# Copying two spread PSUM rows to SBUF on ScalarE at beat 54, in a token tower of 32 images

**Profiler page.** How to read it: one execution, slowest core, us unless ns; L and a number is a source line. 1 busy time by engine, 2 the same in 40 slices (tenths; PEclk the granted TensorE clock), 3 DMA queues, 4 the chain that set the end, 5 groups by cost and what they waited for, 6 DMA issues and landing times.

```text
span 8444.3 us, 128971 instructions
## 1 busy us (share of the span) xinstructions
PE 7410.8 (88%) x44631; PEld 4512.5 (53%) x44631; DVE 5668.8 (67%) x10828; ACT 3950.7 (47%) x5076; POOL 1129.1 (13%) x951
## 2 busy tenths in 40 slices
PE   6995788899888888888998888888889989888887
PEld 6994455555555555455555555555445555555554
DVE  1004577767777777777777777777777777777777
ACT  0001255555454555555555444555555554544554
POOL 2222111101111111111110111111111010111111
PEclk9886699989998898889989998898899998998998
DMA  3331111111111111111111111111111111111111
GB/s 85 90 91 30 30 37 28 36 34 37 31 30 37 29 32 37 37 37 28 34 37 37 28 33 37 27 34 37 37 31 34 34 37 35 30 33 37 27 34 36
DMA packets 259665, 316.89 MB, mean 38 GB/s; under 512 B 32657, under 2 KB 246906, under 8 KB 258852
## 3 DMA queue, kind: packets, MB, share of 16 engines
q1 hardware_dynamic: 258852, 306.76, 15.2%
HBM read 193.24 MB, written 131.91 MB: 39 GB/s over the span
## 4 chain that ended last, share of the span: by engine, by line
PE 55%; DVE 19%; issue 8%; ACT 8%; POOL 1%; DVEq 0%; DMA 0%; ACTq 0%; SPq 0%; PEld 0%; POOLq 0%; PEldq 0%
PE PS L1739 17%; PE PS L1982 12%; PE PS L1748 8%; PE PS L1927 7%; ACT big L1236 4%; DVE smax L1667 3%; DVE decays L1327 3%; PE PS L1762 2%; PE PS L1836 2%; PE PS L1985 2%; DVE decays L1326 1%; DVE gated L1335 1%; DVE gated L1334 1%; PE PS L1866 1%; PE PS L1906 1%
## 5 line engine op out<-in xcount | busy, mean ns | idle before, releaser
L1667 DVE TENSOR_REDUCE smax<-PS 128x1 f32<-128x732 f32 (+1 forms) x2338 | 2110.4, 913 | 1082.9 <-PE PS L1985 876.4
L1236 ACT ACTIVATE big<-PS 128x732 f32<-128x732 f32 (+1 forms) x2304 | 1784.9, 778 | 2248.4 <-PE PS L1985 1464.3
L1982 PE MATMUL PS<-big 96*128 96x366 bf16 (+3 forms) x9284 | 2324.0, 349 | 533.0 <-DVE smax L1667 318.5
L1982 PEld LDWEIGHTS PS<-big 96*128 96x128 bf16 (+3 forms) x9284 | 869.3, 110 | 1818.3 <-DVE smax L1667 529.9
L1985 PE MATMUL PS<-negbig,identb 128*128 128x128 bf16 (+4 forms) x5416 | 1201.3, 223 | 0.0
L1927 PE MATMUL PS<-big,V 128*17 128x366 f32 (+1 forms) x9248 | 1056.5, 536 | 97.2 <-issue 72.2
L1985 PEld LDWEIGHTS PS<-negbig,identb 128*128 128x128 bf16 (+1 forms) x5416 | 590.8, 109 | 199.6 <-issue 64.6
L972 POOL TENSOR_SCALAR V<-Vn 128x384 f32<-128x384 f32 x98 | 95.2, 972 | 3904.6 <-ACT Vn L1139 3494.7
L1739 PE MATMUL PS<-xTE,w_in 96*128 96x366 f32 x1632 | 558.0, 489 | 24.2 <-DVE x L1361 11.2
L1739 PEld LDWEIGHTS PS<-xTE,w_in 96*128 96x128 f32 x1632 | 314.5, 198 | 229.0 <-issue 22.0
L1739 PE MATMUL PS<-xTY,w 96*128 96x366 f32 x1056 | 404.9, 507 | 8.5 <-ACT hotT L1154 8.5
(11 more groups left out here) (264 smaller groups left out, 10854.3 us busy)
## 6 DMA issues: line engine op xcount, KB each, us to landing
big<-scr_qk SPq DMA_DIRECT2D x1188, 91.5 KB, 3.3
scr_qk<-decays SPq DMA_DIRECT2D x132, 411.8 KB, 3.4
big<-in_x SPq DMA_DIRECT2D x34, 588.0 KB
scr_h<-hY SPq DMA_DIRECT2D x33, 576.0 KB, 2.8
hX<-scr_h SPq DMA_DIRECT2D x32, 576.0 KB, 3.7
scr_emb<-scr_tok SPq DMA_DIRECT2D x32, 546.8 KB
inner<-scr_emb SPq DMA_DIRECT2D x34, 480.0 KB
out<-hX SPq DMA_DIRECT2D x33, 480.0 KB
```

The source lines that it names most:

```text
L1236: a.activation(halves(PT[0:w, GH * (n % 2) + hh, :]), pv.wide(job, w), ACT.Exp).then_inc(pv.free(job), 1)
L1667: v.tensor_reduce(smax[0:w, hd, j:j + 1], pv.wide(job, w), AX.XY, ALU.max).then_inc(pv.free(job), 1)
L1982: ins = t.matmul(pv.slot(job)[0:w, c, 0:CW], lhsT=left[0:n_rows, 128 * j:128 * j + w], rhs=right[0:n_rows, c0:c0 + CW], start=True, stop=l ...
```

**Old kernel.**

| what | us |
|---|---|
| time, median of 3 (8427.99 to 8443.08) | 8431.28 |
| profiled execution, its own time | 8446.32 |
| its span | 8444.3 |
| busy: TensorE / VectorE / ScalarE / GpSimd | 7410.8 / 5668.8 / 3950.7 / 1129.1 |
| the pass around 4000 to 4233: VectorE busy | 169.51 of 233.00 |
| in it, 4160 to 4188: TensorE / VectorE / ScalarE busy | 27.09 / 24.45 / 18.87 of 28.00 |
| in it, 4188 to 4200: TensorE / VectorE / ScalarE busy | 8.71 / 10.28 / 7.59 of 12.00 |
| in it, 4200 to 4207: the same | 5.13 / 6.71 / 2.71 of 7.00 |
| VectorE idle before L1361, then L1374, for the matmul of L1800 (whole span) | 14.1 (24 times), 3.1 (4 times) |

**Reference program.**

```python
delta = softplus(dt_i @ w_dt + b_dt)
log_dA = clip(delta[..., None] * A, LOG_EPS, EXP_CLAMP); dA = exp(log_dA)
dBu = delta[..., None] * B_ssm[:, :, None, :] * u[..., None]
log_R = cumsum(log(clip(dA, 1e-07)), axis=1); R = exp(minimum(log_R, EXP_CLAMP))
S = cumsum(dBu * exp(minimum(-log_R, EXP_CLAMP)), axis=1)
y_ssm = einsum('bln,bldn->bld', C_ssm, R * S) + u * D_param
```

**Patch.** The tensor table has B15 and C15 at beat 54, directly ahead of the two products of that beat. ScalarE gets two jobs at beat 54, behind decay1 and decay2, which copy both slots into a new SBUF tile and free them. VectorE waits for these copies and reads the tile. To make room, `ones` is one column, broadcast to 128, and `hotT` lies in a part of `inner`.

```diff
-             (48, "Cc", ["Cc"]), (48, "Bc", ["Bc"]), (56, "B15", ["B15"]), (61, "C15", ["C15"]),
+             (48, "Cc", ["Cc"]), (48, "Bc", ["Bc"]), (54, "B15", ["B15"]), (54, "C15", ["C15"]),
...
-             (54, "decay2"), (55, "e15"), (70, "tail")]
+             (54, "decay2"), (54, "B15"), (54, "C15"), (55, "e15"), (70, "tail")]
...
-        ones = sb("ones", [128, 128])
+        ones = sb("ones", [128, 1])
...
+        bc15 = sb("bc15", [128, 2, NG * LS])
...
-        hotT = sb("hotT", [2 * E, TW], BF16)
+        hotT = inner[0:2 * E, 0:TW // 2].bitcast(BF16)
...
+                for k, job in enumerate(("B15", "C15")):
+                    yield job
+                    a.wait_ge(pv.full(job), pv.filled(job))
+                    a.activation(bc15[:, k, :], pv.slot(job)[:, 0, 0:NG * LS], ACT.Copy).then_inc(pv.free(job), 1)
                 yield "e15"
...
-                v.wait_ge(pv.full("B15"), pv.filled("B15"))
-                B15 = pv.slot("B15")[:, 0, 0:NG * LS].rearrange("p (n t) -> p n t", t=LS)
+                taken("B15")
+                B15 = bc15[:, 0, :].rearrange("p (n t) -> p n t", t=LS)
...
-                ins.then_inc(pv.free("B15"), 1)
-                taken("B15")
+                link(ins)
...
-                    t.matmul(pv.slot(job)[:, 0, 0:NG * LS], lhsT=ones[0:KD, 0:128], rhs=bd, start=True, stop=True) \
+                    t.matmul(pv.slot(job)[:, 0, 0:NG * LS], lhsT=ones[0:KD, 0:1].to_broadcast([KD, 128]), rhs=bd, start=True, stop=True) \
```

More of the change, by code:

```diff
@@ L183 @@
     logits_ready=1, exp_ready=1, hot_ready=1, x3_ready=6, selfprod_ready=2, rest_ready=4, parts2_ready=4, split_ready=4,
-    y1_links=33, y2_links=7, y1_pool_links=6, y2_pool_links=1, q_parts_out=32, k_parts_out=32, stack_in=192, h_out=16,
+    y1_links=35, y2_links=7, y1_pool_links=6, y2_pool_links=1, q_parts_out=32, k_parts_out=32, stack_in=192, h_out=16,
     shift_ready=3, shift_out=48, shift_in=48, self_exp=3, last_exp=1, pv_done=18, pv_taken=3, v_copied=3, ao_ready=3, m_links=30,
@@ L1370, in y1_vector @@
                 yield "e15c"
-                v.wait_ge(pv.full("C15"), pv.filled("C15"))
-                C15 = pv.slot("C15")[:, 0, 0:NG * LS].rearrange("p (n t) -> p n t", t=LS)
+                taken("C15")
+                C15 = bc15[:, 1, :].rearrange("p (n t) -> p n t", t=LS)
                 for m in range(ND):
                     ins = v.tensor_tensor(by_state(x15[:, :])[:, m], by_state(s15[:, :])[:, m], C15, ALU.mult)
-                ins.then_inc(pv.free("C15"), 1)
-                taken("C15")
+                link(ins)
                 yield "e15d"
```

**Estimate beforehand.** VectorE was taken to bound the kernel from beat 54 to the main scans. Per pass +2.5 - 1.45 - 0.95 gave about +0.1 to +0.2 us, over 32 passes +3 to +6 us: 8436 us, range 8390 to 8480.

**After the run.** New time over old: 1.0122, so slower.

The changed kernel took 8537.96 us (median of 4, 8531.89 to 8544.65); the kernel before, measured with it, 8437.18 us (median of 4). The ratio is 1.0122, 95% interval 1.0105 to 1.0138: about 1.2% slower. The profiled execution took 8544.65 us, its span is 8542.6 us.

What follows compares the result with a forecast made beforehand.

Steps and rivals of the forecast that it cites:

- VectorE sets the pace from beat 54 to the main scans: From beat 54 to the main scans VectorE is busy 10.28 of 12 us, then 6.71 of 7; waits chain through it.
- At beat 54 the maximum of VectorE comes 2.5 us late: At beat 54 S needs B15's slot, freed only behind both decay jobs; VectorE's maximum loses some 2.5 us a pass.
- About 1.45 us of it return at once: The product at L1563, started 2.5 us later, runs without GpSimd beside it and is 1.4 to 1.5 us shorter.
- About 0.95 us of VectorE's idle time return: With both slots gone from VectorE's later stretch, most of its 0.92 us wait returns: 0.9 to 1.0 us a pass.
- the sum of the three steps: Per pass, +2.5 for the late maximum, -1.45 for the faster product, -0.95 for idle time: about +0.1 to +0.2 us.
- The three products of B15 and of C15 stay on VectorE, so the change can only give back VectorE's idle time: From beat 54 to the main scans, VectorE keeps these products, so only its idle time there can be won.
- The strongest way to the slower side: GpSimd's product slips too or L1563 stays slow: 1.55 us a pass, 8481 us; chance of slower by over 0.2%: 0.33.

**Why the prediction was wrong.**

The forecast was 8436 us, no change; measured were 8537.96 us against 8437.18, 1.2% slower, outside the range of 8390 to 8480.

**VectorE sets the pace from beat 54 to the main scans: right.** Between the reductions and the mix matmuls both kernels take 26.98 us a pass, and what VectorE gains or loses ahead of that arrives at the mix matmuls (the output projection behind the main scans).

**At beat 54 the maximum of VectorE comes 2.5 us late, as its PSUM slot is freed behind ScalarE's decay jobs: right.** Its wait grew from 0.53 to 2.93 us on average, and it starts 2.4 us later in the pass.

**About 1.45 us of it return at once, as a VectorE product no longer meets GpSimd: right.** It took 0.48 us instead of 1.98, and over the span this product's group fell from 93.6 to 46.7 us.

**About 0.95 us of VectorE's idle time return: right, and too small.** From the B15 products to the next scan a pass takes 5.40 us instead of 6.47. Averaged over 31 passes, the way from the first scan of the 15 states up to the C15 products is 0.96 us shorter (25.03 to 24.07), where the sum of the three steps had said 0.1 to 0.2 longer. That sum was read from one pass. In that pass the way took 24.05 us, and 24.33 in the same pass of the changed kernel, close to the sum; but it was among the shorter ones. The stretch ahead of the B15 products took 13.27 us in it and 13.85 on average, since in 24 other passes VectorE waited for the B15 matmul, 14.1 us in all. The profile before had this wait, and the sum left it out.

**"The three products of B15 and of C15 stay on VectorE, so the change can only give back VectorE's idle time": this step failed.** It took the products' duration to be the same from SBUF as from PSUM. The C15 products run beside a pair of GpSimd products on SBUF. With one operand in PSUM they took 1.57 us a pass (sum of the three, averaged over 31 passes); with both in SBUF they take 4.18, and their group rose from 47.8 to 131.6 us. This is the main cause of the 1.2%. With B15 moved alone and C15 read from PSUM as before, the kernel took 8439.64 us, against 8429.32 for the kernel before. With nothing but the C15 operand read from SBUF (and the new layout), the kernel before rose from 8429.32 to 8518.58 us. The layout alone cost 19.6 us on another chip, so some 70 of these 89 us belong to the operand, an estimate. With GpSimd's pair held back until the C15 products were done, they took 1.58 us again; the kernel still took 8508.02 us, as the pair then fell on the first main scan (2.35 us on average for 1.68) and the two operations behind it, 1.93 us a pass in all.

The Trainium skill, "SBUF — State Buffer", section "Who interferes with whom", says that a VectorE instruction with two SBUF inputs contends with a GpSimd instruction that reads SBUF, and one with at most one SBUF input does not, outside the two-port modes. The traces agree: of the C15 products, those with one operand in PSUM never took over 531 ns beside GpSimd, those with two in SBUF up to 2136. The row for it stood in the profile before: the product that took 1.98 us beside GpSimd, and whose slowness was counted as time to win back, had two SBUF operands; the C15 products beside the same GpSimd line had not.

**Two smaller costs were not in the sum.** The layout: with the layout alone changed, the kernel before took 8443.99 us against 8424.36, 19.6 us more. The traces show it ahead of the loop: in all five with this layout the first C15 product starts 13 to 20 us later than in the one trace of the kernel before. And the clock: from the first mix matmul to the first sum of their result it took 6.25 us on average instead of 5.35, about 28 us over 31 passes. In one pass the granted clock in the stretch of the mix matmuls was 0.60 in the changed kernel and 0.83 in the kernel before:

```profile
4275.00:4287.00 12.00, 11.16 (x48) 8.42 (x49) 3.50 (x6) 1.56 (x2) 1.32 (x1) 0.60 0.01 3
```

```profile
4233.00:4244.00 11.00, 9.27 (x51) 6.58 (x52) 3.92 (x6) 1.56 (x2) 1.30 (x1) 0.83 0.01 1
```

(columns: stretch, length, busy time of TensorE, its weight loads, VectorE, ScalarE, GpSimd, granted clock, DMA share, GB/s). One level is 2.4 GHz, the lower 1.2. Averaged over 31 passes the granted clock from the first mix matmul to the first sum was 0.67 in the changed kernel and 0.85 before, and the mean mix matmul went from 368 to 401 ns. It was 392 and 387, at 0.70 and 0.75, in the two other kernels in which VectorE's stretch from the first scan to the mix was longer than before (the C15 operand alone in SBUF, and GpSimd's pair held back). It was 365, at 0.87, with B15 moved alone and 355, at 0.90, with the layout alone, where the stretch was shorter. That the longer stretch, in which TensorE waits for VectorE, is what lowers the clock fits these numbers but for the order of the last two. No run set the clock apart from the stretch, so this stays open.

The strongest way to the slower side that the forecast named, GpSimd's earlier product slipping along so that the collision at beat 55 stays, did not happen; the collision was a new one.

**What to carry to other kernels.**

Before a VectorE operand is moved from PSUM to SBUF, look at what GpSimd does at the time of each reader: a two-input product is safe beside it only while one input is in PSUM. The rows of the kernel before tell the price, here the same kind of product at 0.49 us alone and 1.98 us beside GpSimd. Moving GpSimd's work away helps only where it does not land on another two-input instruction on the critical path, and room made in SBUF is to be timed alone.

**What the runs showed that was not expected.**

In a collision VectorE lost most of the overlap. Averaged over 31 passes of the changed kernel, the three C15 products lay beside GpSimd for 3.1 us and took 2.6 us longer than alone, while GpSimd's two products took 1.74 and 1.90 us, against 1.72 and 1.74 before. With GpSimd's pair held back both sides paid: in one pass its second product took 3.00 us and VectorE's scan 3.11. Not only plain products collide: in that kernel a scan with two SBUF inputs went from 1.68 us to as much as 3.29 beside GpSimd, and a scalar_tensor_tensor with two from 0.98 to as much as 2.34.

GpSimd's pair does not follow VectorE's delay: it starts some 7 us behind its all-reduce (7.02 us of "issue" in the changed kernel, 6.99 before), and that hangs on VectorE's first scan of the 15 states, ahead of beat 54. A wait put between the two moves the pair by more than the wait seems to say: made to wait for the C15 products, it started 7.4 us behind their end, on the main scans. So a delay at beat 54 shifts VectorE's products against GpSimd's, which is why one collision vanished and another could come.

Laying out SBUF anew, with the same work, cost 19.6 us, and the traces show the loss in a stage that does not use the tiles concerned.

A kernel that keeps C15 in PSUM but frees its slot earlier was not tried.
